# The lower parts of the split keys and all parts of the cross keys move from VectorE to GpSimd

### What does this kernel compute?

```python
for l in range(N_LAYERS):                       # 4
    h = rmsnorm(x, n1[l])
    qkv = h @ Wqkv[l].T + bqkv[l]
    q, k, v = jnp.split(qkv, 3, axis=-1)
    q = apply_rope(split_heads(q, H), cos, sin)
    k = apply_rope(split_heads(k, H), cos, sin)
    v = split_heads(v, H)
    o = merge_heads(sdpa(q, k, v, causal_bias)) @ Wo[l].T + bo[l]
    x = x + o
    h2 = rmsnorm(x, n2[l])
    qc = split_heads(h2 @ Wq_c[l].T, H)
    kv = memory @ Wkv_c[l].T
    kc, vc = jnp.split(kv, 2, axis=-1)
    kc, vc = (split_heads(kc, H), split_heads(vc, H))
    oc = merge_heads(sdpa(qc, kc, vc, cross_bias)) @ Wo_c[l].T
    x = x + oc
    h3 = rmsnorm(x, n3[l])
    x = x + silu(h3 @ Wg[l].T) * (h3 @ Wu[l].T) @ Wd[l].T
```

### What was edited?

GpSimd makes parts 2 and 3 of the keys (a cast and a subtraction of 128x512), between its issues of the transfers of part 1 and of parts 2 and 3. It also makes all three parts of the cross keys (two casts, two subtractions of 128x154). VectorE keeps part 1 and the first rest of the keys, and all parts of the queries. The keys' parts get semaphores of their own. The lengths in the scheduler's table change with it; its priorities do not.

```diff
--- before.py
+++ after.py
@@ -112,7 +112,7 @@
     for i in (1, 0):
         c += [(("rope", b, i), [("pe", 1.72), ("dve", 2.04)], [("norm", b, 1)]),
               (("high", b, i), [("dve", 1.06), ("pool" if i else "sp", 1.8)], [("rope", b, i)]),
-              (("low", b, i), [("dve", 1.06), ("pool" if i else "sp", 1.8)], [("high", b, i, "dve")])]
+              (("low", b, i), [("pool", 3.5)] if i else [("dve", 1.06), ("sp", 1.8)], [("high", b, i, "dve")])]
     c += [(("vals", b), [("pe", 0.89), ("dve", 0.79)], [("norm", b, 1)])]
     for n, top, units, name, slots, values in ((1, "smax", S_UNITS, "scores", A_SLOTS, "values"),
                                                (2, "csmax", C_UNITS, "cscores", C_SLOTS, "cvalues")):
@@ -154,8 +154,8 @@
     if b == 0:
         c += [(("permute1", 0), [("pool", 0.85)], []), (("permute2", 0), [("pool", 0.45)], []),
               (("kvc", 0), [("pe", 0.8), ("act", 0.5)], [("permute2", 0), ("vals", 0)]),
-              (("kchigh", 0), [("dve", 0.5), ("pool", 1.6)], [("kvc", 0)]),
-              (("kclow", 0), [("dve", 0.5), ("pool", 1.6)], [("kchigh", 0, "dve")])]
+              (("kchigh", 0), [("pool", 2.4)], [("kvc", 0)]),
+              (("kclow", 0), [("pool", 2.4)], [("kchigh", 0, "pool")])]
     else:
         c += [(("w1", b), [("sp", 0.8)], [("vals", b)]), (("w2", b), [("sp", 0.4)], [("qc", b)]),
               (("w3", b), [("sp", 0.4)], [("down", b)]), (("late", b), [("sp", 1.7)], [("smax", b, 0), ("masks", 0, 2)])]
@@ -381,7 +381,7 @@
         REDUCED[u[:2], u[2] * PORTIONS // len(S_UNITS if u[0] == "smax" else C_UNITS), k] = u
 PLACES = {}
 for u, k in order("dve"):
-    if u[0] in ("rope", "high", "low"):
+    if u[0] in ("rope", "high"):
         PLACES.setdefault((u[:2], k), []).append(u[2])
 
 
@@ -630,6 +630,7 @@
         rope_ready = sems("rope_ready")
         part1, rest1, part2, part3 = (sems(n) for n in ("part1_ready", "rest1_ready", "part2_ready", "part3_ready"))
         kc_part1, kc_rest1, kc_part2, kc_part3 = (sem(n) for n in ("kcpart1", "kcrest1", "kcpart2", "kcpart3"))
+        k_part2, k_part3 = sems("key_part2_ready"), sems("key_part3_ready")
         q_landed, k_landed, kc_landed = sems("q_landed"), sems("k_landed"), sem("kc_landed")
         m_split = sems("maximum_split")
         m_landed = [sems(f"maximum_landed{p}_") for p in range(PORTIONS)]
@@ -728,7 +729,12 @@
             part, stack = PART[b][i % 2], (QST, KST)[i == 1][b]
             landed = (k_landed if i == 1 else q_landed)[b]
             for n in parts:
-                wait(eng, (part1, part2, part3)[n][b], 3 * l + place("low" if n else "high", b, i, l) + 1)
+                if n == 0:
+                    wait(eng, part1[b], 3 * l + place("high", b, i, l) + 1)
+                elif i == 1:
+                    wait(eng, (k_part2, k_part3)[n - 1][b], l + 1)
+                else:
+                    wait(eng, (part2, part3)[n - 1][b], 2 * l + (i == 2) + 1)
                 restack(eng, part, stack, i == 1, n, landed)
 
         def regroup(eng, b, tile, row, landed):
@@ -1359,12 +1365,27 @@
                 elif s == "permute2":
                     wait(pool, s_w2, 16 * (l + 1))
                     permute(W2P[:, :], W2[:, W_QC * P:(W_KC + 1) * P], s_w2p)
-                elif s in ("high", "low") and at[0] == 1:
-                    restack_parts(pool, b, 1, l, (0,) if s == "high" else (1, 2))
+                elif s == "high" and at[0] == 1:
+                    restack_parts(pool, b, 1, l, (0,))
+                elif s == "low" and at[0] == 1:
+                    wait(pool, rest1[b], 2 * l + place("high", b, 1, l) + 1)
+                    nc.gpsimd.tensor_copy(PART[b][1][:, 1, :], RB[b][1][:, :]).then_inc(k_part2[b], 1)
+                    wait(pool, k_part2[b], l + 1)
+                    nc.gpsimd.tensor_tensor(PART[b][1][:, 2, :], RB[b][1][:, :], PART[b][1][:, 1, :], ALU.subtract)\
+                        .then_inc(k_part3[b], 1)
+                    restack_parts(pool, b, 1, l, (1, 2))
                 elif s == "kchigh":
+                    wait(pool, W.free(("kvc", 0), l), W.read(("kvc", 0), l))
+                    nc.gpsimd.tensor_copy(KCPART[:, 0, :], KC32[:, :]).then_inc(kc_part1, 1)
                     wait(pool, kc_part1, l + 1)
+                    nc.gpsimd.tensor_tensor(KCREST[:, :], KC32[:, :], KCPART[:, 0, :], ALU.subtract).then_inc(kc_rest1, 1)
                     restack(pool, KCPART, KCST, 1, 0, kc_landed)
                 elif s == "kclow":
+                    wait(pool, kc_rest1, l + 1)
+                    nc.gpsimd.tensor_copy(KCPART[:, 1, :], KCREST[:, :]).then_inc(kc_part2, 1)
+                    wait(pool, kc_part2, l + 1)
+                    nc.gpsimd.tensor_tensor(KCPART[:, 2, :], KCREST[:, :], KCPART[:, 1, :], ALU.subtract)\
+                        .then_inc(kc_part3, 1)
                     for i, ready in ((1, kc_part2), (2, kc_part3)):
                         wait(pool, ready, l + 1)
                         restack(pool, KCPART, KCST, 1, i, kc_landed)
@@ -1503,20 +1524,9 @@
                     else:
                         dve.wait_ge(W.free(("qc", b), l), W.read(("qc", b), l))
                     v.tensor_copy(PART[b][i][:, 1, :], RB[b][i][:, :]).then_inc(part2[b], 1)
-                    dve.wait_ge(part2[b], 3 * l + place("low", b, at[0], l) + 1)
+                    dve.wait_ge(part2[b], 2 * l + (at[0] == 2) + 1)
                     v.tensor_tensor(PART[b][i][:, 2, :], RB[b][i][:, :], PART[b][i][:, 1, :], ALU.subtract)\
                         .then_inc(part3[b], 1)
-                elif s == "kchigh":
-                    dve.wait_ge(W.free(("kvc", 0), l), W.read(("kvc", 0), l))
-                    v.tensor_copy(KCPART[:, 0, :], KC32[:, :]).then_inc(kc_part1, 1)
-                    dve.wait_ge(kc_part1, l + 1)
-                    v.tensor_tensor(KCREST[:, :], KC32[:, :], KCPART[:, 0, :], ALU.subtract).then_inc(kc_rest1, 1)
-                elif s == "kclow":
-                    dve.wait_ge(kc_rest1, l + 1)
-                    v.tensor_copy(KCPART[:, 1, :], KCREST[:, :]).then_inc(kc_part2, 1)
-                    dve.wait_ge(kc_part2, l + 1)
-                    v.tensor_tensor(KCPART[:, 2, :], KCREST[:, :], KCPART[:, 1, :], ALU.subtract)\
-                        .then_inc(kc_part3, 1)
                 elif s in ("smax", "csmax"):
                     t, i0, n = (S_UNITS if s == "smax" else C_UNITS)[at[0]]
                     k = (t + 1) * P if s == "smax" else S
```

### Where does the old version spend its time?

How to read it: one execution, slowest core, us unless ns; L and a number is a source line. 1 busy time by engine, 2 the same in 40 slices (tenths; PEclk the granted TensorE clock), 3 DMA queues, 4 the chain that set the end, 5 groups by cost and what they waited for, 6 DMA issues and landing times.

```text
span 863.4 us, 14508 instructions
## 1 busy us (share of the span) xinstructions
PE 739.5 (86%) x6032; PEld 342.8 (40%) x6034; DVE 524.6 (61%) x858; ACT 407.2 (47%) x547; POOL 60.8 (7%) x107
## 2 busy tenths in 40 slices
PE   4677899897788998977889998878899989899997
PEld 1424453333344433333444343334443325354443
DVE  4799943556969435579674355997734564742412
ACT  2107586452364864434657644255774536342200
POOL 4101100010110000110100001110000000000000
PEclk9759999999999999999999999999999999999999
DMA  3513311211130121211301303021022000000000
GB/s 105 166 31 121 131 41 47 63 53 50 53 95 30 43 70 37 80 35 45 92 30 44 101 4 103 12 80 38 32 69 62 20 25 17 1 1 0 1 12 12
DMA packets 30974, 44.26 MB, mean 51 GB/s; under 512 B 7076, under 2 KB 22948, under 8 KB 30654
## 3 DMA queue, kind: packets, MB, share of 16 engines
q1 hardware_dynamic: 26558, 31.91, 12.4%
q0 software_dynamic: 4352, 11.44, 4.3%
HBM read 12.48 MB, written 0.52 MB: 15 GB/s over the span
## 4 chain that ended last, share of the span: by engine, by line
PE 55%; DVE 27%; ACT 7%; issue 4%; DMA 4%; SPq 3%; POOL 0%; another core or an unknown queue 0%; ACTq 0%; DVEq 0%; POOLq 0%
DVE mx L1526 16%; PE wide L1077 11%; PE wide L1183 6%; PE wide L842 4%; ACT prob L1255 4%; PE wide L858 4%; PE wide L922 3%; PE wide L1191 3%; PE wide L923 3%; PE wide L1045 2%; PE wide L930 2%; PE wide L1013 2%; PE wide L1096 2%; DMA qstack<-part 2%; SPq L709 2%
## 5 line engine op out<-in xcount | busy, mean ns | idle before, releaser
L1526 DVE TENSOR_REDUCE mx<-wide 128x2 f32<-128x768 f32 (+4 forms) x240 | 234.5, 1031 | 87.4 <-PE wide L955 44.2
L1255 ACT ACTIVATE prob<-wide 128x1024 f32<-128x1024 f32 (+1 forms) x224 | 216.0, 1023 | 93.4 <-PE wide L1027 59.9
L949 PE MATMUL wide<-kstack,qstack 64*128 64x512 bf16 (+3 forms) x512 | 69.9, 329 | 27.7 <-DVE mx L1526 12.3
L1077 PE MATMUL wide<-prob,va 128*32 128x512 f32 (+3 forms) x1024 | 75.5, 435 | 10.7 <-ACT prob L1255 4.8
L1013 PE MATMUL wide<-qstack,kstack 64*128 64x384 bf16 (+3 forms) x512 | 64.0, 315 | 20.8 <-DVE mx L1526 19.1
L858 PE MATMUL wide<-ident_bf 128*128 128x512 bf16 x284 | 70.7, 388 | 5.0 <-issue 5.0
L1259 ACT ACTIVATE oa<-wide 128x512 f32<-128x512 f32 x64 | 38.4, 600 | 60.5 <-PE wide L1077 60.5
L955 PE MATMUL wide<-tri_q,ident_halves 64*128 64x128 bf16 (+2 forms) x704 | 62.8, 261 | 0.0
L1219 ACT ACTIVATE ra<-wide,eps 128x512 f32<-128x512 f32 x34 | 23.3, 684 | 72.7 <-PE wide L842 52.5
L1027 PE MATMUL wide<-tri_k,ident_halves 64*128 64x256 bf16 (+1 forms) x640 | 57.4, 259 | 0.0
L1183 PE MATMUL wide<-qstack,wv_t 128*128 128x512 f32 x128 | 56.0, 593 | 0.1
(11 more groups left out here) (198 smaller groups left out, 1000.5 us busy)
## 6 DMA issues: line engine op xcount, KB each, us to landing
qstack<-part SPq DMA_DIRECT2D x96, 128.0 KB
kstack<-part POOLq DMA_DIRECT2D x48, 128.0 KB, 2.7
od<-oa SPq DMA_DIRECT2D x16, 256.0 KB, 2.4
on<-oa POOLq DMA_DIRECT2D x16, 256.0 KB, 2.7
w<-in_w SPq DMA_DIRECT2D x4, 832.0 KB, 4.9
wv_t<-in_wv SPq DMA_DIRECT2D x1, 2048.0 KB, 10.6
w<-in_w SPq DMA_DIRECT2D x4, 320.0 KB, 2.8
w<-in_w SPq DMA_DIRECT2D x4, 256.0 KB, 3.5
```

The costliest lines, as they stand in the source:

```text
L949: pe.matmul(slot[:, o:o + keys], QST[b][r, i0 + k, t * P:(t + 1) * P], KST[b][r, i0 + k, 0:keys], start=(k == 0), stop=False, skip_group_c ...
L1077: mm = pe.matmul(W.at(u, l)[32 * j:32 * j + 32, kt * P:L], operand, probs, start=(kt == 0), stop=(kt == NT - 1 or s == "cvalues"))
L1255: nc.scalar.activation(PR[0:rows, E.buffer(piece, l), :], W.at(piece, l)[0:rows, :], ACT.Exp, scale=SCALE).then_inc(W.free(piece, l), 1)
L1526: v.tensor_reduce(MX[b][:, p, t, :, i:i + n], banks.rearrange("p a (h k) -> p a h k", k=k), AX.X, ALU.max).then_inc(W.free(piece, l), 1)
```

### How fast was the old version?

| | before |
|---|---|
| median of 3 runs | 867.44 us |
| the profiled execution | 865.19 us |
| its span in the trace | 863.4 us |
| granted TensorE clock, share of full | 0.963 |
| TensorE matmuls busy | 739.5 us (86%) |
| VectorE busy | 524.6 us (61%), 858 instructions |
| ScalarE busy | 407.2 us (47%) |
| GpSimd busy | 60.8 us (7%), 107 instructions |

### What happened to the run time?

Change in run time: +2.1%.

The changed kernel takes 885.06 us (median of 4 runs, 881.55 to 890.38), the kernel before 866.99 us in the same rounds: the ratio is 1.021, with a 95% interval of 1.017 to 1.025. It is slower by 18 us. The profiled execution has a span of 881.6 us against 863.4.

A forecast was written before the change was run, and what follows sets the result against it. The prediction took TensorE to bound the kernel, with VectorE behind it (55% and 27% of the chain). From 867.4 us it took 2 for less VectorE work and added 3 for the new order: 868 us, range 859 to 883.

The forecast's parts named there:

- the term for the new order: All engines' lists, later units reordered under unchanged priorities: a charge of 3 us, about 0.4 us per layer and batch.
- The strongest way to the other side: One more reduction before a path unit in eight passes, 10 us; Pool's delays 2 us: 880 us; chance of slower 0.33.
- the direct loss: Keys' transfers behind GpSimd's longer work, read in one layer's stretch: they don't set the end, so near 0.
- GpSimd's last issue: Keys' transfers in that stretch: last issue at about 244 us, while the queries' queue issues from 244.31 for 4.03 us.
- VectorE idles longer ahead of the rotation: Queries' rotation at 240.29 us: without the keys' lower cut VectorE idles longer than 0.26 us and starts at the same time.
- GpSimd's subtraction: Making the keys' parts on GpSimd: one subtraction estimated at 1.1 us.
- 13 us less work on VectorE: Keys' cast and subtraction, eight times, 8.9 us, plus cross keys' cuts, 4 us: about 13 us off VectorE.
- a gain of 2 us from it: VectorE work on the chain elsewhere: 27% of 13 us, 3.5 us at most, counted as 2.

### Why was the prediction wrong?

It forecast 868 us, within 859 to 883, and no change; measured were 885.06 us.

The main cause: planning with the new lengths turned one decision of the scheduler in layer 0. The products with the values of the first sequence's second group of heads, which had stood ahead of the second sequence's 22 score units, came to stand behind all of them, by a margin of 0.02 us in the plan. ScalarE, starved of scores, idled 17.3 us and 6.3 us more, and TensorE waited at VectorE's reductions with a granted clock of 0.70. With that one unit made more urgent in the scheduler, and no other number changed, the kernel took 868.2 us instead of 885.1. With the new order and none of the work moved it took 884.1 us.

The step that failed is the term for the new order. The prediction charged 3 us, "about 0.4 us per layer and batch", as if a new plan were a small displacement spread evenly over eight passes. It was 16.6 us (884.1 less 867.5), and it fell in one place. The term rested on no row. The lists on the engines are part of the kernel, and they could be had from its source: the scheduler's own computed end, 826.4 us before and 843.5 after, differs by 17.1 us.

The strongest way to the other side was named in the prediction: reordered lists, with 880 us, but with the wrong form: one more reduction in front of a unit in each pass. What happened was a block of 22 units in front of one unit, once.

A second step failed too. The prediction put the direct loss, by GpSimd's longer work, near 0: it read that from one stretch and gave it to all. It holds for that stretch, the second sequence in layer 1. The kernel with that one priority changed keeps the order of before there:

```profile
239.31 1.57 POOL L711 DMA_DIRECT2D kstack<-part  x3 [30.86 <-DVE part L1517]
...
241.66 0.75 DVE L1493 SCALAR_TENSOR_TENSOR ra<-wide,vec_permuted,cos_t 128x512 f32<-128x512 f32 x1 [2.22 <-PE wide L881]
242.78 1.60 POOL L711 DMA_DIRECT2D kstack<-part  x3
244.28 4.30 SPq L711 DMA_DIRECT2D qstack<-part  x6
251.93 4.35 DVE L1537 TENSOR_REDUCE mx<-wide 128x8 f32<-128x1024 f32 x4 [4.79 <-PE wide L962]
```

GpSimd's last issue ends at 244.38 us (forecast: about 244), the queries' issues begin at 244.28 and the reductions at 251.93, where the kernel before has 252.04. VectorE idles longer ahead of the rotation, 2.22 us instead of 0.26, as foretold. GpSimd's subtraction took 1.16 us, estimated 1.1.

But in the first sequence the queries go first and the keys' transfers end last. There the longer unit is on the path: with the order of before kept, the moved work cost 9 us (876.6 against 867.5), 6 of them by the keys alone. In that kernel's profiled execution, which lost 15.7 us, the first scores came 3.1 us later in layer 0, while VectorE idled 3.6 us. At the start of each later layer TensorE idled 2.7 to 3.2 us instead of 1.7 to 2.1, and in two of the three the matmuls restarted at half rate.

With the new lengths, and the one unit made more urgent, this doesn't show in the time. VectorE is busy while layer 0 waits for its keys, and 18 fillers instead of 13 (matmuls that only keep TensorE busy) stand ahead of the keys' wait in the later layers. Fillers and idle time together are still 0.4 to 1.6 us longer there than before (5.3 to 6.2 us against 4.6 to 5.0), but what follows runs at the full rate. So in the new order the moved work cost little (885.1 us with it, 884.1 without), but by things that the prediction didn't see: that this term came out near 0 was luck.

The prediction foretold 13 us less work on VectorE and a gain of 2 us from it. The changed kernel has 10.0 us less. With that one unit made more urgent VectorE is busy 8.7 us less (515.9 against 524.6), and the ratio to the kernel before is 0.998, with 0.995 to 1.001: there is no net gain. Whether a small gain was used up by the longer waits for the keys is not shown.

### What carries over to other kernels?

Where instructions are laid out by a scheduler with fixed priorities, a change of a length is a change of every list: compute and compare both orders before anything else, and look for a unit that fell behind a whole block of others, as one such flip costs more than an estimate per unit can hold, and can hang on 0.02 us of the plan. Test the work and the order apart, with each held fixed in turn; here the two don't add (the moved work alone cost 9 us, the new order alone 17, both together 18). And read the path in each of the staggered streams, as the transfer that ends last in one need not in the other.

### What did the runs show that was not expected?

A longer length in the plan made a faster kernel: 3.8 us instead of 3.5 for a unit that was not changed gave 868.6 us instead of 885.1.

An idle time of TensorE that was 1.06 us longer cost 2.7 us more behind it. With the order of before kept and the work on GpSimd, in layer 2, the clock was 0.56 in the stretch around the end of 2.99 us of idle time, and from there to the first sequence's next addition it took 6.79 us (376.15 to 382.94); in the kernel before, after 1.93 us at a clock of 1.00, it took 4.08 us (369.01 to 373.09). The length of the idle time alone doesn't tell: one layer later in the same execution 3.16 us were followed by matmuls at the full rate, while with only the keys moved 2.42 us were followed by the slow one.

VectorE is slowed beside GpSimd, but by little. The changed kernel in layer 0, timeline:

```profile
37.09 1.15 POOL L1374 TENSOR_TENSOR part<-rb,part 128x512 bf16<-128x512 f32 x1 [0.26 <-POOL part L1372]
37.72 1.07 DVE L1497 TENSOR_TENSOR ra<-ra,rb 128x512 f32<-128x512 f32 x1
```

An addition that takes 0.69 us alone took 1.07 beside GpSimd's subtraction. The Trainium skill, "SBUF — State Buffer", Summary: rules for kernel authors, says that a VectorE operation with two inputs in SBUF and a GpSimd operation that reads SBUF exclude each other: the second waits until the first is done. GpSimd's lasted to 38.24 us, 0.52 after VectorE's start, and VectorE lost 0.38: the trace agrees in kind, with a loss somewhat below a full wait. A few tenths at a time are small against the 16 us.
